# Squares, copies and warm-up matmuls ahead of the attention of a fused layer on eight cores

## The chip, the cores and the metric

The kernel runs on the eight cores of one Trainium2 chip, two dies of four cores. All cores run the same program on different rows and exchange nothing. The metric is the device time in microseconds of the slowest core, as the median of several executions. TensorE is PE in the rows, VectorE is DVE, ScalarE is ACT, GpSimd is POOL, SyncE is SP.

## The reference

One transformer layer for inputs of 4 x 1024 x 128 in f32:

```
h = layernorm(x);  16 heads of 8 channels
q = h * rotation, k = h * entangle, v = h          (per head and channel)
x = x + softmax(q k^T / sqrt(8)) v
g = layernorm(x)
x = x + ffn(g)      ffn: two ternary-weight layers (128 -> 512 -> 128), squared relu,
                    the first with a low-rank term gate * (g v^T fast_b^T u^T)
```

## The kernel before, in words

Each core takes half of one sequence as queries (512 rows) and all 1024 rows as keys. It is written engine by engine, in five blocks that run side by side and meet only at semaphores; each engine works through its block in the order in which it is written, so that order is the only scheduler.

The start, which the change touches, runs so. Two DMAs bring the rows (`load_rows`, 512 rows each), nine more the weights, among them `fast_b` and `u` (`s_fbu`). VectorE takes the statistics of each tile of 128 rows, ScalarE normalises tiles 0 to 3 (L403), VectorE tiles 4 to 7 (L747). TensorE first runs `warm_up` matmuls on a constant tile (L450, `WARM_UP[0]` of them; their result is read by nobody), waits for `fast_b` and `u`, transposes both (L464, L466, the "low-rank transposes"), runs `WARM_UP[1]` more warm-ups, and transposes the eight normalised tiles into two PSUM banks, `rows_ps[0]` and `rows_ps[1]` (L476). Then:

- ScalarE copies the first bank to `XT` (L407), squares the second (L409) and copies it (L410); VectorE squares the first half from `XT` (L804).
- VectorE makes the queries `Q0` (L806) and the first half of the keys `K0` (`first_keys(0)`, L811) of the first four heads.
- TensorE, after `WARM_UP[2]` warm-ups, sums the squares by head (L486); VectorE takes their maximum (L816); TensorE, after `WARM_UP[3]` warm-ups, spreads it to all rows (L501), and VectorE makes of it a bound of the scores and a flag (L818 to L823).
- TensorE multiplies out the low-rank weights (L504, L510) around the first scores (L495), waits for the flag, branches on it (L643; the branch is not taken here), and runs two small matmuls (L648) whose semaphore releases the first two exponentials.

From there on 64 units follow. Unit n is one exponential of 128 x 1024 scores on ScalarE (L423). TensorE makes the scores of the first four heads in f32, two units at a time (`score_quad`, L495), those of the other heads in bf16 (L565), and multiplies the exponentials with the values (`pv`, L585). In the first 16 units each pair waits in turn: exponential, scores, exponential. Six PSUM banks make the ring of scores; `rows_ps` are banks 4 and 5 of it. The feed-forward layer closes the program.

`WARM_UP = [15, 2, 2, 2]` stands at L93. Two of the lines quoted:

```
            warm_up(WARM_UP[0], o_bank)
            pe.wait_ge(s_const, 1)
            pe.wait_ge(s_fbu, 32)
            nc.tensor.transpose(bank(0)[0:RANK, 0:RANK], fb_sb[:, :], ident[0:RANK, 0:RANK])
```

Of the kernel before, what the change touches and what calls it, by code (L numbers as in the profile page):

```python
# [12 lines left out]
ACT = mybir.ActivationFunctionType  # L13
ALU = mybir.AluOpType
# [5 lines left out]
P = 128  # L20
# [69 lines left out]
W_AT = [33, 41]  # L90
FFN_T_AT = 59
FFN_H_AT = 61
WARM_UP = [15, 2, 2, 2]  # L93


def build(nc, x_in, rot, ent, fast_b, w_fc, w_proj, u_in, v_in, gate, out):
    with ExitStack() as ctx:
# [3 lines left out]
        def sem(name):  # L101
            return ctx.enter_context(nc.semaphore(name))
# [3 lines left out]
        def bank(i):  # L106
            return psum[:, HALF * i:HALF * (i + 1)]
# [114 lines left out]
        s_shifts = sem("s_shifts_of_rows")  # L222
        s_flag = sem("s_flag")
        s_wc, s_own = sem("s_w_column"), sem("s_first_heads_marked")
        s_xt, s_xc = sem("s_rows_transposed"), sem("s_rows_transposed_copied")
        s_k0, s_q0 = sem("s_first_keys"), sem("s_first_queries")
        s_ks, s_qs = sem("s_k_places"), sem("s_q_places")
        s_moved = [sem(f"s_operands_moved{g}") for g in range(1, GROUPS)]
# [163 lines left out]
        def _(act):  # L392
# [10 lines left out]
                    nc.scalar.activation(XN[:, t, :], X[:, t, :], ACT.Identity, bias=nmr[:, t:t + 1],  # L403
                                         scale=rstd[:, t:t + 1]).then_inc(s_norm[0], 1)

            act.wait_ge(s_xt, 1)
            nc.scalar.copy(XT[:, 0:OWN], rows_ps[0]).then_inc(s_xc, 1)  # L407
            act.wait_ge(s_xt, 2)
            nc.scalar.activation(squares[:, OWN:T], rows_ps[1], ACT.Square).then_inc(s_sq, 1)  # L409
            nc.scalar.copy(XT[:, OWN:T], rows_ps[1]).then_inc(s_xc, 1)  # L410
            act.wait_ge(s_lt, 1)
            nc.scalar.copy(fbT[:, :], bank(0)[0:RANK, 0:RANK])
            nc.scalar.copy(uT[:, :], o_bank[0:RANK, :]).then_inc(s_lr, 1)
# [32 lines left out]
        def _(pe):  # L446
            def warm_up(n, ps):

                for _ in range(n):
                    nc.tensor.matmul(ps, warm[:, 0:P], warm[:, :], start=True, stop=True)  # L450
# [27 lines left out]

            transpose_rows(0)
            transpose_rows(1)  # L480
            warm_up(WARM_UP[2], bank(1))

            pe.wait_ge(s_hw, 1)
            pe.wait_ge(s_sq, 2)
            for t in range(TILES):
# [10 lines left out]
                                            start=True, stop=True, tile_position=(QUAD_ROWS * h, 0))  # L496
                return last

            warm_up(WARM_UP[3], bank(1))
            pe.wait_ge(s_bound, 1)  # L500
            nc.tensor.matmul(bounds_ps, bounds[:, :].to_broadcast([P, P]), ident[:, :], start=True, stop=True).then_inc(s_bb, 1)  # L501
            pe.wait_ge(s_lw, 32)
# [10 lines left out]
            def maxima():  # L513
# [8 lines left out]
                    pe.wait_ge(m_read, step)  # L522


                pe.wait_ge(s_k0, 2)
                pe.wait_ge(s_xc, 2)
                pe.wait_ge(s_id16, 1)
                for moved in s_moved:
                    pe.wait_ge(moved, 16 * 2 * GP)
# [117 lines left out]
            for _ in range(2):  # L647
                nc.tensor.matmul(aux_ps[:, 0:P], warm[:, 0:P], warm[:, 0:P], start=True, stop=True).then_inc(s_S, 1)  # L648

            ahead = 2  # L650
            for n, (G, jt, _) in enumerate(UNITS):

                pe.wait_ge(s_E, n + 1)
                if n % 2 == 0 and ahead < QUAD_UNITS:
                    if ahead == 2:
                        pe.wait_ge(s_xc, 2)
                        pe.wait_ge(s_q0, 2)
                    if ahead == TILES:
                        pe.wait_ge(s_k0, 2)
                    score_quad(ahead // 2, Q0S).then_inc(s_S, 2)  # L660
                    ahead += 2
                if n % 2 == 1:
                    while QUAD_UNITS <= ahead < len(UNITS) and ahead <= n + BUFFERS:
                        score(ahead)
                        ahead += 1
                    other_work(n)
                    if width_of(G) == QW:
                        pv(G, jt - 1)
                    pv(G, jt)
# [44 lines left out]
        def _(dve):  # L714
# [85 lines left out]
            norm(3)  # L800
            w_by_head()

            dve.wait_ge(s_xc, 1)
            nc.vector.tensor_tensor(out=squares[:, 0:OWN], in0=XT[:, 0:OWN], in1=XT[:, 0:OWN], op=ALU.mult).then_inc(s_sq, 1)  # L804
            dve.wait_ge(s_wc, 3)
            nc.vector.tensor_scalar(Q0[:, :], XT[:, 0:OWN], w_own[:, 0:1], None, ALU.mult).then_inc(s_q0, 1)  # L806

            def first_keys(i):
                dve.wait_ge(s_xc, i + 1)
                dve.wait_ge(s_own, 2)  # L810
                nc.vector.tensor_scalar(K0[:, OWN * i:OWN * (i + 1)], XT[:, OWN * i:OWN * (i + 1)], own[:, 0:1], others[:, 0:1],  # L811
                                        ALU.mult, ALU.add).then_inc(s_k0, 1)

            first_keys(0)
            dve.wait_ge(s_sums, 1)
            nc.vector.tensor_reduce(bounds[:, :], sums_ps, AX_X, ALU.max).then_inc(s_bound, 1)  # L816
            dve.wait_ge(s_bb, 1)
            nc.vector.tensor_reduce(bmax[:, :], bounds_ps, AX_X, ALU.max).then_inc(s_bmax, 1)  # L818
            dve.wait_ge(s_bmax, 1)
# [8 lines left out]
            nc.vector.tensor_scalar(shift_part[:, :], shift_all[:, :], 1.0 / D, None, ALU.mult).then_inc(s_shifts, 1)  # L828
            dve.wait_ge(s_shifts, 1)
            nc.vector.tensor_scalar(Q0S[:, :], XT[:, 0:OWN], w_own[:, 0:1], shift_row[:, 0:1], ALU.mult, ALU.add).then_inc(s_q0, 1)  # L830
            first_keys(1)

            def split_keys():
                dve.wait_ge(s_xc, 2)
                ch.link(nc.vector.tensor_copy(KS[:, 0, :], XT[:, :]))
                dve.wait_ge(s_lt, 3)
                nc.vector.tensor_copy(low_rank[:, :, :].rearrange("p t c -> p (t c)"), o_bank).then_inc(s_lr, 1)
                ch.link(nc.vector.tensor_tensor(out=XR[:, :], in0=XT[:, :], in1=KS[:, 0, :], op=ALU.subtract))
                ch.link(nc.vector.tensor_copy(KS[:, 3, :], XR[:, :]))
                nc.vector.tensor_tensor(out=KS[:, 5, :], in0=XR[:, :], in1=KS[:, 3, :], op=ALU.subtract)  # L840
                for place, source in ((1, 0), (2, 0), (4, 3)):
                    last = nc.vector.tensor_copy(KS[:, place, :], KS[:, source, :])
                last.then_inc(s_ks, 1)
# [213 lines left out]
```

## Time and profile before

| what | us |
|---|---|
| median of 3 runs (91.95, 92.0, 92.88) | 92.0 |
| the profiled execution | 92.0 |
| its slowest core, from first to last instruction | 90.3 |
| spans of the eight cores | 88.9 to 90.3 |
| TensorE busy, of 90.3 | 78.7 (87%) |
| ScalarE busy | 71.7 (79%) |
| VectorE busy | 41.5 (46%) |

The profiled execution took 92.0 us and its slowest core's span is 90.3 us: 1.7 us lie outside the span. A row of the timeline has its start, its length, the engine, the line, the operation with output and input, and in brackets how long the engine had been idle and who ended that. PEld is the weight load of a matmul; it is issued as the matmul before it starts, so the distance of two loads is that of two matmuls. PEclk is the clock that TensorE was granted, 1.00 for 2.4 GHz and 0.50 for 1.2 GHz; the record holds no value below 1.00 in the first microseconds, where the distances of the matmuls tell the clock.

### The profile page before, as it was taken

The page shows a single profiled execution, that of the slowest core. Times are in us where ns is not written, and L with a number is a line of the kernel's source. Part 1 is how long each engine was busy: PE and PEld are TensorE (multiplying, and loading weights), DVE is VectorE, ACT ScalarE, POOL GpSimd, SP SyncE. Part 2 cuts the span into 40 slices and gives each one's busy share as a digit, 9 for nine tenths or more (in the row PEclk, how much of TensorE's full clock was granted, in tenths as well). Part 3 has the DMA queues.
Part 4 walks back from the last instruction along what each step waited for, and adds up shares of the span by engine and source line. Part 5 has one row for each costly group of instructions (what it writes and reads, how often), then busy time and mean ns, then how long its engine had stood idle before and what let it go on. Part 6 is the DMA issues. An engine that isn't in the chain of part 4 may idle for free.

```text
span 90.3 us, 1632 instructions; the slowest of 8 cores (88.9 to 90.3 us)
## 1 busy us (share of the span) xinstructions
PE 78.7 (87%) x636; PEld 29.3 (32%) x636; DVE 41.5 (46%) x120; ACT 71.7 (79%) x85; POOL 22.7 (25%) x40
## 2 busy tenths in 40 slices
PE   3999694999999987888889898899899999999960
PEld 1336263122222211121112211132255444568950
DVE  4497769999789508600000030030067035557450
ACT  4955816827888889999999999999999999707620
POOL 5866039800004999960000000000000000000030
PEclk9999999759999999999999999999999999999999
DMA  1655000003978897400000000000000000000003
GB/s 29 204 115 143 0 0 11 0 7 40 140 173 143 122 172 179 81 0 11 0 0 0 0 0 0 0 7 0 0 0 7 0 0 0 0 0 7 0 0 116
DMA packets 3898, 3.85 MB, mean 43 GB/s; under 512 B 1184, under 2 KB 2736, under 8 KB 3888
## 3 DMA queue, kind: packets, MB, share of 16 engines
q1 hardware_dynamic: 3744, 3.45, 19.3%
q10 hardware_dynamic: 144, 0.26, 1.0%
q8 instruction: 7, 0.11, 0.5%
q14 instruction: 3, 0.02, 0.1%
HBM read 1.09 MB, written 0.26 MB: 15 GB/s over the span
## 4 chain that ended last, share of the span: by engine, by line
ACT 53%; PE 39%; DVE 2%; issue 2%; DVEq 0%
ACT E L423 52%; PE psum L495 11%; PE psum L585 7%; PE psum L450 7%; PE psum L613 4%; PE psum L616 4%; PE psum L565 2%; PE psum L510 1%; PE psum L609 1%; ACT XT L407 1%; PE psum L592 1%; PE psum L466 1%; DVE warm L716 1%; PE psum L501 1%; DVE Q L806 1%
## 5 line engine op out<-in xcount | busy, mean ns | idle before, releaser
L423 ACT ACTIVATE E<-psum 128x1024 f32<-128x1024 f32 x62 | 57.8, 1087 | 4.1 <-PE psum L495 4.1
L585 PE MATMUL psum<-E,V 128*32 128x512 f32 (+1 forms) x320 | 35.4, 528 | 0.0
L565 PE MATMUL psum<-QT,KT 64*128 64x512 bf16 (+1 forms) x128 | 14.8, 324 | 4.3 <-ACT E L423 4.3
L565 PEld LDWEIGHTS psum<-QT,KT 64*128 64x128 bf16 x128 | 5.0, 93 | 23.5 <-ACT E L423 22.9
L387 POOL TENSOR_TENSOR y<-projected,X 128x256 f32<-128x256 f32 x1 | 0.7, 726 | 46.7 <-ACT projected L441 46.7
L585 PEld LDWEIGHTS psum<-E,V 128*32 128x32 f32 x320 | 7.4, 109 | 14.8 <-issue 9.5
L987 DVE COPY W<-psum 128x512 f32<-128x512 f32 x2 | 1.4, 692 | 21.2 <-PE psum L602 21.2
L495 PE MATMUL psum<-Q_with_shift,K 32*128 32x512 f32 x56 | 8.5, 680 | 2.0 <-ACT E L423 1.5
L450 PE MATMUL psum<-warm 128*128 128x512 bf16 x21 | 7.6, 517 | 1.5 <-DVE warm L716 1.5
L933 DVE COPY o_sb<-psum 128x256 f32<-128x256 f32 (+1 forms) x3 | 1.5, 513 | 9.2 <-PE psum L585 9.2
L382 POOL TENSOR_TENSOR w_above<-w_above,w_below 128x512 f32<-128x512 f32 x2 | 2.9, 1459 | 10.7 <-DVE w_below L925 10.7
L495 PEld LDWEIGHTS psum<-Q_with_shift,K 32*128 32x128 f32 x56 | 2.4, 200 | 8.3 <-ACT E L423 8.3
L616 PE MATMUL psum<-W,relu 128*128 128x128 f32 x32 | 4.2, 278 | 0.0
L613 PE MATMUL psum<-fT,W 128*128 128x256 f32 x16 | 4.2, 392 | 0.0
L450 PEld LDWEIGHTS psum<-warm 128*128 128x128 bf16 x21 | 2.5, 125 | 5.0 <-issue 3.3
L616 PEld LDWEIGHTS psum<-W,relu 128*128 128x128 f32 x32 | 3.9, 191 | 0.2
L367 POOL COPY V<-XN 128x128 f32<-128x128 f32 (+1 forms) x6 | 2.6, 484 | 4.6 <-DVE shift_all L823 4.6
L423 ACT ACTIVATE E<-psum,shift_all 128x1024 f32<-128x1024 f32 x2 | 2.1, 1110 | 1.8 <-PE psum L648 1.8
L968 DVE TENSOR_TENSOR w_fc<-w_fc,low_rank 128x512 f32<-128x512 f32 x1 | 1.7, 1743 | 3.6 <-POOL w_fc L384 3.6
L613 PEld LDWEIGHTS psum<-fT,W 128*128 128x128 f32 x16 | 2.8, 190 | 0.9 <-issue 0.6
L353 POOL TENSOR_TENSOR rstd<-var,neg_half 128x2 f32<-128x2 f32 x4 | 2.7, 700 | 1.1 <-DVE var L736 1.1
L429 ACT ACTIVATE relu<-psum 128x512 f32<-128x512 f32 x1 | 0.6, 598 | 2.9 <-PE psum L613 2.9
(126 smaller groups left out, 81.6 us busy)
## 6 DMA issues: line engine op xcount, KB each, us to landing
KT<-KS SPq DMA_DIRECT2D x6, 256.0 KB, 4.7
QT<-QS SPq DMA_DIRECT2D x6, 128.0 KB, 4.3
X<-in_x ACTq DMA_DIRECT2D x1, 256.0 KB, 3.5
X<-in_x SPq DMA_DIRECT2D x1, 256.0 KB, 3.3
w_fc<-in_L_ffn_w_fc SPq DMA_DIRECT2D x1, 256.0 KB, 3.7
w_proj<-in_L_ffn_w_proj SPq DMA_DIRECT2D x1, 256.0 KB, 4.6
out<-y SPq DMA_DIRECT2D x2, 128.0 KB, 2.0
u_sb<-in_L_ffn_u SPq DMA_DIRECT2D x1, 32.0 KB, 4.6
```

The lines of the kernel that those rows point to most:

```text
L353: nc.gpsimd.tensor_tensor(out=rstd[:, tiles], in0=var[:, tiles], in1=neg_half[:, 0:STEP], op=ALU.pow).then_inc(s_rstd, 1)
L367: last = nc.gpsimd.tensor_copy(V[:, :, HG * g:HG * (g + 1), :][:, :, slots, at:at + D], channels)
L382: nc.gpsimd.tensor_tensor(out=o, in0=x, in1=z, op=op).then_inc(s_step, 1)
L423: nc.scalar.activation(E[:, n % SLOTS, :, :].rearrange("p k n -> p (k n)"), psum[:, HALF * first:HALF * (first + BANKS)], ACT.Exp, bias=sh ...
L450: nc.tensor.matmul(ps, warm[:, 0:P], warm[:, :], start=True, stop=True)
L495: last = nc.tensor.matmul(score_bank(n, bk), K0[rows, P * jt:P * (jt + 1)], queries[rows, :], start=True, stop=True, tile_position=(QUAD_R ...
L565: last = nc.tensor.matmul(score_bank(n, bk)[:, width * i:width * (i + 1)], KT[rows, x, P * jt:P * (jt + 1)], QT[rows, x, P * tiles[0]:P * ...
L585: last = nc.tensor.matmul(o_bank[VW * h:VW * (h + 1), columns], V[:, jt, HG * g + h, :], E[:, n % SLOTS, bk, width * i:width * (i + 1)], s ...
L613: return nc.tensor.matmul(ps, W1[:, P * c:P * (c + 1)], fT[:, f, :], start=True, stop=True)
L616: return nc.tensor.matmul(ps, relu2[:, f, c, P * t:P * (t + 1)], W2[:, c, :], start=c == 0, stop=c == HC - 1)
L933: nc.vector.tensor_copy(o_sb[r % 2][:, 0:width], o_bank[:, P * tiles[0]:P * tiles[0] + width]).then_inc(s_ev, 1)
L968: wc.link(nc.vector.tensor_tensor(out=wfc[:, :, :], in0=wfc[:, :, :], in1=low_rank[:, :, :], op=ALU.add))
```

## The change

ScalarE squares both halves out of PSUM, one behind the other, and then copies the second half; VectorE copies the first half out of PSUM, behind ScalarE's square of the same bank. The first half of `K0` is made in two pieces: the 128 columns that the first scores read, and the other 384 behind the maximum. `s_xc` becomes two semaphores. On TensorE the first run of warm-ups has 9 instead of 15, the run behind the low-rank transposes 5 instead of 2, the two ahead of the sums go, and 5 warm-ups are added behind the branch, into `rows_ps[0]`, with a wait for both copies.

```
-WARM_UP = [15, 2, 2, 2]
+WARM_UP = [9, 5, 2, 5]
...
-            act.wait_ge(s_xt, 1)
-            nc.scalar.copy(XT[:, 0:OWN], rows_ps[0]).then_inc(s_xc, 1)
-            act.wait_ge(s_xt, 2)
-            nc.scalar.activation(squares[:, OWN:T], rows_ps[1], ACT.Square).then_inc(s_sq, 1)
-            nc.scalar.copy(XT[:, OWN:T], rows_ps[1]).then_inc(s_xc, 1)
+            for i in range(2):
+                act.wait_ge(s_xt, i + 1)
+                nc.scalar.activation(squares[:, OWN * i:OWN * (i + 1)], rows_ps[i], ACT.Square).then_inc(s_sq, 1)
+            nc.scalar.copy(XT[:, OWN:T], rows_ps[1]).then_inc(s_xc[1], 1)
...
             transpose_rows(0)
             transpose_rows(1)
-            warm_up(WARM_UP[2], bank(1))
...
-            warm_up(WARM_UP[3], bank(1))
+            warm_up(WARM_UP[2], bank(1))
             pe.wait_ge(s_bound, 1)
...
             for _ in range(2):
                 nc.tensor.matmul(aux_ps[:, 0:P], warm[:, 0:P], warm[:, 0:P], start=True, stop=True).then_inc(s_S, 1)
+            pe.wait_ge(s_xc[0], 1)
+            pe.wait_ge(s_xc[1], 1)
+            warm_up(WARM_UP[3], rows_ps[0])
...
-            dve.wait_ge(s_xc, 1)
-            nc.vector.tensor_tensor(out=squares[:, 0:OWN], in0=XT[:, 0:OWN], in1=XT[:, 0:OWN], op=ALU.mult).then_inc(s_sq, 1)
+            dve.wait_ge(s_sq, 1)
+            nc.vector.tensor_copy(XT[:, 0:OWN], rows_ps[0]).then_inc(s_xc[0], 1)
             dve.wait_ge(s_wc, 3)
+            dve.wait_ge(s_xc[0], 1)
             nc.vector.tensor_scalar(Q0[:, :], XT[:, 0:OWN], w_own[:, 0:1], None, ALU.mult).then_inc(s_q0, 1)
...
-            first_keys(0)
+            first_keys(0, slice(0, P))
             dve.wait_ge(s_sums, 1)
             nc.vector.tensor_reduce(bounds[:, :], sums_ps, AX_X, ALU.max).then_inc(s_bound, 1)
+            first_keys(0, slice(P, OWN))
...
-            first_keys(1)
+            first_keys(1, slice(OWN, T))
```

On TensorE, from its first instruction to the spreading of the bound; `warm` is the warm-up's operand, `fb_sb` and `u_sb` are the low-rank weights, `XN` the normalised rows. Before:

```order
L450 MATMUL psum<-warm 128x512 x15
L464 MATMUL psum<-ident,fb_sb 16x16
L466 MATMUL psum<-ident,u_sb 16x128 x4
L450 MATMUL psum<-warm 128x512 x2
L471 ISA
L476 MATMUL psum<-ident,XN 128x128 x8
L450 MATMUL psum<-warm 128x512 x2
L486 MATMUL psum<-w_abs_by_head,squares 128x16 x8
L450 MATMUL psum<-warm 128x512 x2
L501 MATMUL psum<-ident,bounds 128x128
```

On TensorE at the same place, after:

```order
L449 MATMUL psum<-warm 128x512 x9
L463 MATMUL psum<-ident,fb_sb 16x16
L465 MATMUL psum<-ident,u_sb 16x128 x4
L449 MATMUL psum<-warm 128x512 x5
L470 ISA
L475 MATMUL psum<-ident,XN 128x128 x8
L483 MATMUL psum<-w_abs_by_head,squares 128x16 x8
L449 MATMUL psum<-warm 128x512 x2
L498 MATMUL psum<-ident,bounds 128x128
```

Six warm-ups have gone from ahead of the low-rank transposes, three more stand between these and the transposes of the rows, and none between those and the sums.

On TensorE behind the branch, after; before, the row of five warm-ups is not there:

```order
L640 UNCONDITIONAL_BRANCH
L645 MATMUL psum<-warm 128x128 x2
L449 MATMUL psum<-warm 128x512 x5
L492 MATMUL psum<-Q_with_shift,K 128x512 x4
L582 MATMUL psum<-E,V 32x512 x4
```

The five stand between the two matmuls that release the first exponentials and the second scores.

On VectorE, from the copy of the first half to the maximum over all rows, after; `Q` and `K` are the queries and keys of the first heads, `bounds` the maximum of the sums. Before, the first row is a product `squares<-XT`, the two `K` rows are one of 128x512 ahead of `bounds`:

```order
L804 COPY XT<-psum 128x512
L807 TENSOR_SCALAR Q<-XT,w_of_first_heads 128x512
L812 TENSOR_SCALAR K<-XT,of_first_heads,of_other_heads 128x128
L816 TENSOR_REDUCE bounds<-psum 128x1
L812 TENSOR_SCALAR K<-XT,of_first_heads,of_other_heads 128x384
L819 TENSOR_REDUCE bound_of_scores<-psum 128x1
```

Three quarters of the first keys now stand behind the maximum.

## Rows read from the trace of the kernel before

**Rows 1.** Spans and mean granted clock of three of the eight cores
```profile
core 2: 88.9 us, clock 1.000
...
core 4: 89.0 us, clock 1.000
...
core 7: 90.3 us, clock 0.981
```

**Rows 2.** The chain that ended last, core 7: start us, us, what
```profile
1.53 5.86 PE psum L450 x15
...
11.39 0.49 PE psum L501 x2
...
14.40 1.12 ACT E L423
...
32.23 35.96 ACT E L423 x39
```

**Rows 3.** Timeline of core 7, weight loads of the first warm-ups
```profile
4.07 0.15 PEld L450 LDWEIGHTS psum<-warm 128*128 128x128 bf16 x1 [0.28 <-issue]
4.50 0.15 PEld L450 LDWEIGHTS psum<-warm 128*128 128x128 bf16 x1 [0.28 <-issue]
...
6.58 0.32 PEld L450 LDWEIGHTS psum<-warm 128*128 128x128 bf16 x2 [0.23 <-issue]
```

**Rows 4.** Timeline of core 2, TensorE and ScalarE
```profile
1.53 6.36 PE L450 MATMUL psum<-warm 128*128 128x512 bf16 x15 [1.53 <-DVE warm L716]
...
16.04 1.14 PE L495 MATMUL psum<-Q_with_shift,K 32*128 32x512 f32 x8 [1.21 <-ACT E L423]
...
14.87 2.12 ACT L423 ACTIVATE E<-psum,shift_all 128x1024 f32<-128x1024 f32 x2 [1.81 <-PE psum L648]
```

**Rows 5.** Timeline of core 4, TensorE
```profile
1.53 4.83 PE L450 MATMUL psum<-warm 128*128 128x512 bf16 x15 [1.53 <-DVE warm L716]
6.65 0.17 PE L464 MATMUL psum<-ident,fb_sb 16*16 16x16 f32 x1 [0.28 <-DMA u_sb<-in_L_ffn_u]
```

**Rows 6.** Timeline of core 7, the issue of the load of `u`, then the DMA list
```profile
2.64 0.42 SPq L300 DMA_DIRECT2D u_sb<-in_L_ffn_u  x1
...
u_sb<-in_L_ffn_u SPq DMA_DIRECT2D x1, 32.0 KB, 4.6
```

**Rows 7.** Timeline of core 7, TensorE from the low-rank transposes on
```profile
7.36 0.17 PE L464 MATMUL psum<-ident,fb_sb 16*16 16x16 f32 x1
7.46 0.60 PE L466 MATMUL psum<-ident,u_sb 128*16 128x128 f32 x4
7.90 0.59 PE L450 MATMUL psum<-warm 128*128 128x512 bf16 x2
8.33 1.04 PE L476 MATMUL psum<-ident,XN 128*128 128x128 f32 x8
...
15.56 1.14 PE L495 MATMUL psum<-Q_with_shift,K 32*128 32x512 f32 x8 [1.21 <-ACT E L423]
```

**Rows 8.** Windows of cores 0 and 2: stretch, length, busy (instructions) by engine, PEclk
```profile
16.70:20.10 3.40, 3.40 (x20) 0.81 (x16) 3.33 (x4) 2.21 (x3) 1.37 (x2) 0.50 0.02 5
...
16.70:20.10 3.40, 3.40 (x32) 0.76 (x24) 3.33 (x5) 2.75 (x4) 1.93 (x2) 1.00 0.02 5
```

**Rows 9.** Timeline of core 7, VectorE ahead of the bound, the sums, and a copy
```profile
9.59 0.69 DVE L804 TENSOR_TENSOR squares<-XT 128x512 bf16<-128x512 f32 x1 [0.80 <-ACT XT L407]
10.20 0.48 DVE L806 TENSOR_SCALAR Q<-XT,w_of_first_heads 128x512 f32<-128x512 f32 x1
10.43 0.34 PE L486 MATMUL psum<-w_abs_by_head,squares 128*128 128x16 bf16 x8 [0.63 <-DVE squares L804]
10.59 0.54 DVE L811 TENSOR_SCALAR K<-XT,of_first_heads,of_other_heads 128x512 f32<-128x512 f32 x1
11.05 0.28 DVE L816 TENSOR_REDUCE bounds<-psum 128x1 f32<-128x128 f32 x1
14.74 0.69 DVE L837 COPY low_rank<-psum 128x512 f32<-128x512 f32 x1
```

More of the change, by code:

```diff
@@ L224, in build @@
         s_wc, s_own = sem("s_w_column"), sem("s_first_heads_marked")
-        s_xt, s_xc = sem("s_rows_transposed"), sem("s_rows_transposed_copied")
+        s_xt, s_xc = sem("s_rows_transposed"), [sem(f"s_rows_transposed_copied{i}") for i in range(2)]
         s_k0, s_q0 = sem("s_first_keys"), sem("s_first_queries")
@@ L522, in made @@
                     pe.wait_ge(m_read, step)
-                pe.wait_ge(s_k0, 2)
-                pe.wait_ge(s_xc, 2)
+                pe.wait_ge(s_k0, 3)
+                pe.wait_ge(s_xc[1], 1)
                 pe.wait_ge(s_id16, 1)
@@ L648, in _ @@
                 nc.tensor.matmul(aux_ps[:, 0:P], warm[:, 0:P], warm[:, 0:P], start=True, stop=True).then_inc(s_S, 1)
+            pe.wait_ge(s_xc[0], 1)
+            pe.wait_ge(s_xc[1], 1)
+            warm_up(WARM_UP[3], rows_ps[0])
             ahead = 2
@@ L655, in _ @@
                     if ahead == 2:
-                        pe.wait_ge(s_xc, 2)
                         pe.wait_ge(s_q0, 2)
                     if ahead == TILES:
-                        pe.wait_ge(s_k0, 2)
+                        pe.wait_ge(s_k0, 3)
                     score_quad(ahead // 2, Q0S).then_inc(s_S, 2)
@@ L801, in _, with first_keys @@
             w_by_head()
-            dve.wait_ge(s_xc, 1)
-            nc.vector.tensor_tensor(out=squares[:, 0:OWN], in0=XT[:, 0:OWN], in1=XT[:, 0:OWN], op=ALU.mult).then_inc(s_sq, 1)
+            dve.wait_ge(s_sq, 1)
+            nc.vector.tensor_copy(XT[:, 0:OWN], rows_ps[0]).then_inc(s_xc[0], 1)
             dve.wait_ge(s_wc, 3)
+            dve.wait_ge(s_xc[0], 1)
             nc.vector.tensor_scalar(Q0[:, :], XT[:, 0:OWN], w_own[:, 0:1], None, ALU.mult).then_inc(s_q0, 1)
-            def first_keys(i):
-                dve.wait_ge(s_xc, i + 1)
+            def first_keys(i, tokens):
+                dve.wait_ge(s_xc[i], 1)
                 dve.wait_ge(s_own, 2)
-                nc.vector.tensor_scalar(K0[:, OWN * i:OWN * (i + 1)], XT[:, OWN * i:OWN * (i + 1)], own[:, 0:1], others[:, 0:1],
-                                        ALU.mult, ALU.add).then_inc(s_k0, 1)
-            first_keys(0)
+                nc.vector.tensor_scalar(K0[:, tokens], XT[:, tokens], own[:, 0:1], others[:, 0:1], ALU.mult, ALU.add).then_inc(s_k0, 1)
+            first_keys(0, slice(0, P))
             dve.wait_ge(s_sums, 1)
             nc.vector.tensor_reduce(bounds[:, :], sums_ps, AX_X, ALU.max).then_inc(s_bound, 1)
+            first_keys(0, slice(P, OWN))
             dve.wait_ge(s_bb, 1)
@@ L830, in _ @@
             nc.vector.tensor_scalar(Q0S[:, :], XT[:, 0:OWN], w_own[:, 0:1], shift_row[:, 0:1], ALU.mult, ALU.add).then_inc(s_q0, 1)
-            first_keys(1)
+            first_keys(1, slice(OWN, T))
             def split_keys():
-                dve.wait_ge(s_xc, 2)
+                dve.wait_ge(s_xc[1], 1)
                 ch.link(nc.vector.tensor_copy(KS[:, 0, :], XT[:, :]))
```

## The prediction

> **What bounds the kernel now.** Read the cores first: core 7 is the slowest with 90.3 us at a mean clock of 0.981, while cores 2 and 4 end at 88.9 and 89.0 us with 1.000 [rows 1]. So the time is that of a core whose TensorE clock fell, and the change has to be followed core by core. Then the chain of core 7: from 32.23 us on ScalarE's exponentials run one behind the other for 35.96 us, 39 of them, so whatever comes late before that comes late at the end, us for us [rows 2]. Ahead of it the chain runs through TensorE from 1.53 us and reaches the first exponential at 14.40 us [rows 2].
>
> Two stretches are low in clock. The first is the start: the weight loads of the first warm-ups follow each other at 0.43 us (4.07, 4.50), which for 512 columns is 1.2 GHz, and the last ones of core 7 at half of that (a pair in 0.32 us at 6.58) [rows 3]. The clock rises at a different moment in each core though all start at 1.53 us: the same 15 warm-ups take 4.83 us in core 4 and 6.36 us in core 2 [rows 4, 5]. Fifteen at 0.427 us would last 6.4 us, so core 2 needed nearly all of them at the low level; what TensorE had done there before it rose was to run without a gap. The second is behind the branch: TensorE waits 1.21 us for the first exponential [rows 7], and after it the clock of some cores is at 0.50 for 3.4 us (core 0, 16.7 to 20.1: 20 matmuls) while core 2 keeps 1.00 and does 32 in the same stretch [rows 8]. Core 2 had the same wait of 1.21 us, only half a microsecond later, at 16.04 [rows 4].
>
> **The change part by part**, against the profiled execution's own 92.0 us, which equals the median of the runs: span 90.3 plus 1.7 outside.
>
> *Squares and copies.* In core 7 VectorE's square starts at 9.59 and the maximum at 11.05, 1.46 us later; the sums wait for that square [rows 9]. After: VectorE copies out of PSUM (0.69 us for this form, L837), now waits for the end of it, makes Q0 (0.39 to the next start) and a quarter of the keys (0.46 to the next start, so 0.12): 1.20 us, with the handover some 1.25. The sums no longer wait for VectorE but for ScalarE's second square. Gain 0.2 us; at least 0, if ScalarE's second square is late, at most 0.35, three quarters of the keys' 0.46. The other 384 columns lie beside L501 (0.49 us in the chain [rows 2]) and cost 0; without that cover they would cost 0.35.
>
> *Filler behind the branch.* Five warm-ups fill the 1.21 us of waiting: at the high level 5 x 0.215 = 1.08 us (two took 7.90 to 8.33, [rows 7]), so they end before the exponential and cost nothing; at the low level 5 x 0.43 = 2.15, which is 0.9 too long, and the second scores queue behind them. The copies they wait for are long done. What they buy is the fall: from first exponential to end core 7 took 90.3 - 14.40 = 75.9 us, core 2 without a fall 88.9 - 14.87 = 74.03 [rows 1, 2, 4]. Gain up to 1.87 us in core 7. In cores 2 and 4 there is nothing to gain.
>
> *Fewer warm-ups at the start.* This is the term on which I disagree with the edit. Nine at the low level end at 1.53 + 9 x 0.427 = 5.37 us. `u` lands at 2.64 + 4.6 = 7.24 us in core 7 [rows 6]; in core 4 TensorE waited for it until 6.65 [rows 5]. So TensorE, which was busy without a gap until its clock rose, now stands still for 1.3 to 1.9 us. A core whose clock has risen by then (core 4) has lost nothing yet; core 7 rose at about 6.5, core 2 later still, and they reach the gap at the low level. What follows in core 7:
> - low-rank transposes, 7.36 to 7.90 now, 0.54 us [rows 7]; at the low level up to 1.08;
> - five warm-ups instead of two, in front of the row transposes on the same queue: 5 x 0.43 = 2.15 at the low level instead of 0.43;
> - so the row transposes start at 7.24 + 1.08 + 2.15 = 10.47 instead of 8.33 [rows 7]: 2.1 us late. With the high level: 7.24 + 0.54 + 1.08 = 8.86, 0.5 us late, since five warm-ups behind `u` are more than two even then.
>
> How long the low level then lasts no row shows; both ends: not at all beyond the warm-ups (0 more), or until the first exponential. The chain from L501 at 11.39 to 14.40 is 3.0 us of TensorE work [rows 2], the four transposes that ScalarE waits for are half of the 1.04 us of the eight [rows 7], 0.5, so at half clock up to 3.5 us more. In the fallen stretch the clock came back while TensorE was busy without a gap (3.40 of 3.40 us [rows 8]); here TensorE waits for ScalarE's squares and VectorE's maximum, which speaks for staying low some way into the chain. I take the transposes, the sums (0.34 [rows 9]) and L501 as low, 0.5 + 0.3 + 0.5 = 1.3 us, and high from the first scores on. The nearest row is the fallen stretch: the low level does not end at once but after 3.4 us.
>
> The skill has a rule against this term: Trainium skill, "TensorE: Matmul & The Clock Gate", section "What's actually happening", says that low is the default state which activity releases, that the moment differs from run to run of one kernel, and that the cost of the ramp is under 1% of a typical span. By 1% the whole clock loss of the start would be at most 0.9 us, and the sum would come out near the third case below. The moments of rows 4 and 5 agree with the first two parts; the third no run here shows for a start with a gap in it.
>
> *Sum for core 7:* 90.3 - 0.2 - 1.87 + 2.1 + 1.3 = 91.6, plus 1.7 = **93.3 us**. Other cores: those that have risen before 5.4 us keep to about 89; those like core 2 or 0 gain less behind the branch and lose the same at the start. One such core in eight is enough, since the slowest counts.
>
> **The rivals.**
>
> *The two clocks cancel.* The low level ends with the five warm-ups, the row transposes run high: 90.3 - 0.2 - 1.87 + 2.1 = 90.3, time 92.0. For it: five warm-ups and five transposes without a gap are what the clock rose on before. Against: they begin only when `u` has landed, and from row transposes on there are waits.
>
> *The clock holds at the start; faster.* Nine warm-ups are enough, or the gap does no harm: core 7 90.3 + 0.5 - 0.2 - 1.87 = 88.7; cores 2 and 4 lose only the 0.2, so the slowest is 89.0 - 0.2 = 88.8, time 90.5. For it: cores 2 and 4 crossed a wait of 1.21 us without falling. Against: core 2 needed nearly 15 gapless warm-ups; and what decides is the core that rises last.
>
> *Worse than forecast.* The low level lasts through the filler and the scores: 2.1 + 3.5 for the start, filler 0.9 too long, no gain behind the branch since the scores are as slow as in the fallen stretch: 90.3 - 0.2 + 5.6 + 0.9 = 96.6, time 98.3. It decides from the point where the flag comes and TensorE is still low. A branch of the forecast, not its likeliest size.
>
> *The filler does not hold the clock* (it falls all the same): forecast or cancelling case plus 1.87. For it: the clock fell in cores with the work ahead of the wait nearly as dense. Against: of 1.21 us only 0.1 stays idle.
>
> **How the numbers follow.** A difference under 1% (0.9 us) can hardly be told from none by a measurement of this kernel. Forecast with its worse branch: 0.46, from 92.9 to 98.3, all slower. Cancelling: 0.31, from 91.1 to 92.9, within 1%. The clock holds: 0.23, about 90.5, faster. The range leaves out the worst of the forecast and the edge of the fast case: 90.4 to 95.8; the forecast's own is 92.9 to 95.8. Faster 0.23, same 0.31, slower 0.46.
>
> **What would show it.** Right: in several cores the weight loads of the five warm-ups behind the low-rank transposes follow at 0.43 us; a gap on TensorE between about 5.4 us and the landing of `u`; the first exponential of the slowest core at 17 us or later; behind the branch the clock at 1.00. The squares' term: from the start of VectorE's copy to its maximum 1.2 to 1.3 us instead of 1.46. The forecast is wrong if the row transposes of every core start by 9 us at the high level (then the third case holds), or if they start late but the first exponential of the slowest core stands at 16.5 us or before (then the two clocks cancel).

## The result and the profile after

The changed kernel takes 95.05 us (median of 4 runs, 94.23 to 95.17) against 92.13 us; the ratio is 1.0253 with a 95% interval of 1.0131 to 1.0375. The forecast was 93.3 us, slower. The ratios leave out runs in which several cores of one die were long at a low clock; in these kernels a low clock is the very loss that is looked at, so that a ratio can lie below the quotient of the medians, and both are given.

The profiled execution took 95.0 us, 93.3 of them the span of core 0. The cores, with their spans and the mean granted clock of TensorE, to be read beside [rows 1]:

```profile
core 0: 93.3 us, clock 1.000
core 1: 93.0 us, clock 0.945
core 2: 91.1 us, clock 1.000
core 3: 89.1 us, clock 1.000
core 4: 91.6 us, clock 0.961
core 5: 88.6 us, clock 1.000
core 6: 92.8 us, clock 0.960
core 7: 89.6 us, clock 1.000
```

There is no single loss to look for. Core 0 is the slowest at a mean clock of 1.000, core 1 nearly as slow at 0.945, and cores 3, 5 and 7 are as fast as before. The eight cores have to be read in three sorts.

*Core 0: the start.* Its TensorE, from the first warm-ups to the second scores (start, length, line, operation, count, idle time before and what ended it), the counterpart of [rows 4, 5, 7]:

```profile
1.53 4.02 PE L449 MATMUL psum<-warm 128*128 128x512 bf16 x9 [1.53 <-DVE warm L716]
7.80 0.18 PE L463 MATMUL psum<-ident,fb_sb 16*16 16x16 f32 x1 [2.25 <-DMA u_sb<-in_L_ffn_u]
7.91 1.02 PE L465 MATMUL psum<-ident,u_sb 128*16 128x128 f32 x4
8.73 2.34 PE L449 MATMUL psum<-warm 128*128 128x512 bf16 x5
10.86 1.91 PE L475 MATMUL psum<-ident,XN 128*128 128x128 f32 x8
...
15.68 1.87 PE L492 MATMUL psum<-Q,K 32*128 32x512 f32 x8
...
18.48 1.24 PE L449 MATMUL psum<-warm 128*128 128x512 bf16 x5
```

The nine warm-ups end at 5.55, `u` arrives 2.25 us later, and everything up to the scores runs at half speed: the four low-rank transposes take 1.02 us instead of 0.60, the five warm-ups 2.34, the first scores 1.87 instead of 1.14. The weight loads of the five stand 0.42 us apart, the lower of the two levels:

```profile
9.16 0.15 PEld L449 LDWEIGHTS psum<-warm 128*128 128x128 bf16 x1 [0.28 <-issue]
9.58 0.15 PEld L449 LDWEIGHTS psum<-warm 128*128 128x128 bf16 x1 [0.28 <-issue]
```

The chain of core 0 that ended last (start, length, what), beside [rows 2]:

```profile
2.65 5.01 DMA u_sb<-in_L_ffn_u
...
8.94 2.13 PE psum L449 x5
11.07 1.72 PE psum L475 x8
...
18.69 1.12 ACT E L422
```

The load of `u` is on the chain, the first exponential stands at 18.69 instead of 14.40 us, and from it to the end are 93.3 - 18.69 = 74.61 us.

*Cores 1, 4 and 6: a fall further on.* Core 1 had risen in time and crossed its gap of 0.78 us ahead of `u` without harm: its five warm-ups are fast. It fell behind the sums:

```profile
6.12 0.17 PE L463 MATMUL psum<-ident,fb_sb 16*16 16x16 f32 x1 [0.78 <-DMA u_sb<-in_L_ffn_u]
6.66 1.24 PE L449 MATMUL psum<-warm 128*128 128x512 bf16 x5
...
10.54 0.34 PE L483 MATMUL psum<-w_abs_by_head,squares 128*128 128x16 bf16 x8 [0.78 <-ACT squares L408]
...
12.53 2.09 PE L492 MATMUL psum<-Q,K 32*128 32x512 f32 x8
...
16.43 2.34 PE L449 MATMUL psum<-warm 128*128 128x512 bf16 x5
18.70 2.09 PE L492 MATMUL psum<-Q_with_shift,K 32*128 32x512 f32 x8
```

The same core in a window (stretch, length, busy time of the engines, granted clock behind them):

```profile
12.00:14.00 2.00, 2.00 (x11) 0.97 (x11) 1.79 (x9) 0.36 (x1) 1.00 (x3) 0.50 0.00 0
```

Core 4 is of the same kind. Core 6 pays twice: its five warm-ups take 2.34 us as in core 0, its sums are fast again (0.34 us), and then it falls like core 1.

*Cores 2, 3, 5 and 7: the clock holds, and something else waits.* Core 7 is at its first exponential at 14.40 as before, keeps the clock, and still needs 89.6 - 14.40 = 75.2 us to its end, where the two unfallen cores of before needed 74.03 and 74.25. (Core 2 has the low start besides, 2.34 us for the five, and is at the high level again by its sums.) Core 7's second scores, TensorE and then the weight loads beside it:

```profile
15.56 1.13 PE L492 MATMUL psum<-Q_with_shift,K 32*128 32x512 f32 x7
17.44 0.69 PE L492 MATMUL psum<-Q_with_shift,K 32*128 32x512 f32 x1 [0.74 <-issue]
...
17.44 0.18 PEld L492 LDWEIGHTS psum<-Q_with_shift,K 32*128 32x128 f32 x1 [1.57 <-issue]
```

Seven of the eight matmuls go at 15.56; the eighth comes 1.88 us after the first, waiting for no semaphore ("issue"). The list of transfers of that core in the window 14.6 to 15.6 us shows what arrives meanwhile, one packet of instructions on that queue, at 14.98, 0.9 us behind the first matmul after the branch (14.07):

```profile
q8 instruction: 1, 0.02, 5.7%
```

*The squares.* VectorE of core 7, beside [rows 9]:

```profile
9.59 0.69 DVE L804 COPY XT<-psum 128x512 f32<-128x512 f32 x1 [0.59 <-ACT squares L408]
10.39 0.49 DVE L807 TENSOR_SCALAR Q<-XT,w_of_first_heads 128x512 f32<-128x512 f32 x1
10.79 0.34 DVE L812 TENSOR_SCALAR K<-XT,of_first_heads,of_other_heads 128x128 f32<-128x128 f32 x1
11.05 0.28 DVE L816 TENSOR_REDUCE bounds<-psum 128x1 f32<-128x128 f32 x1
```

From the copy to the maximum 0.80 + 0.40 + 0.26 = 1.46 us, to the hundredth what it was, and the maximum starts at 11.05 in both kernels.

### The profile page after: what moved, and what is told of

Read it like the earlier page. It is cut to its first block, busy times and chain, and to the rows that moved or that the text cites. A ratio compares the mean times of both kernels' runs of the same rounds, so it can differ in the third digit from the quotient of the medians.

```text
span 93.3 us, 1636 instructions; the slowest of 8 cores (88.6 to 93.3 us)
## 1 busy us (share of the span) xinstructions
PE 80.6 (86%) x636; PEld 30.6 (33%) x636; DVE 41.5 (44%) x121; ACT 71.8 (77%) x85; POOL 21.7 (23%) x40
## 4 chain that ended last, share of the span: by engine, by line
ACT 52%; PE 35%; DMA 5%; SPq 2%; issue 1%; DVE 0%; DVEq 0%
ACT E L422 51%; PE psum L492 11%; DMA u_sb<-in_L_ffn_u 5%; PE psum L582 4%; PE psum L610 4%; PE psum L613 4%; PE psum L449 3%; PE psum L475 2%; PE psum L562 2%; PE psum L465 1%; PE psum L507 1%; SPq L298 1%; PE psum L606 1%; ACT squares L408 1%; PE psum L589 1%
## 5 line engine op out<-in xcount | busy, mean ns | idle before, releaser
L582 PE MATMUL psum<-E,V 128*32 128x512 f32 (+1 forms) x320 | 33.9, 516 | 0.0
L449 PE MATMUL psum<-warm 128*128 128x512 bf16 x21 | 8.6, 569 | 1.5 <-DVE warm L716 1.5
L408 ACT ACTIVATE squares<-psum 128x512 bf16<-128x512 f32 x2 | 1.2, 597 | 4.3 <-PE psum L475 4.3
```

Of the source, the lines that this page charges most:

```text
L408: nc.scalar.activation(squares[:, OWN * i:OWN * (i + 1)], rows_ps[i], ACT.Square).then_inc(s_sq, 1)
L582: last = nc.tensor.matmul(o_bank[VW * h:VW * (h + 1), columns], V[:, jt, HG * g + h, :], E[:, n % SLOTS, bk, width * i:width * (i + 1)], s ...
```

## The experiments

Each kernel was timed with the kernel before on the same chip. The table gives, from the profiled execution of each, the range over the eight cores of the first exponential's start and of the time from it to the core's end; the last column counts the cores, over all runs, with a mean granted clock of 0.97 or less (one fall behind the branch alone reads 0.98).

| kernel | median us | ratio (95%) | first exponential | from it to the end | cores at 0.97 or less |
|---|---|---|---|---|---|
| before | 91.9 to 92.2 | 1 | 13.91–14.87 | 74.03–75.90 | 19 of 512 |
| changed | 95.05 | 1.0253 (1.0131–1.0375) | 13.64–18.69 | 74.61–76.38 | 10 of 32 |
| start undone | 94.38 | 1.0173 (1.0106–1.0241) | 14.18–17.18 | 74.98–75.92 | 22 of 48 |
| start alone | 93.51 | 1.0149 (1.0101–1.0197) | 14.48–16.89 | 74.01–75.46 | 5 of 48 |
| filler alone | 93.23 | 1.0053 (0.9988–1.0119) | 13.99–15.57 | 75.17–76.77 | 1 of 48 |
| squares alone | 92.06 | 0.9986 (0.9933–1.0039) | 13.91–14.87 | 73.99–75.56 | 3 of 48 |
| two put back | 94.48 | 1.0227 (1.0171–1.0282) | 14.51–16.51 | 75.10–76.62 | 0 of 48 |
| filler, block moved | 95.47 | 1.0374 (1.0329–1.0420) | 15.78–17.68 | 73.86–76.03 | 16 of 48 |
| block alone | 94.97 | 1.0331 (1.0298–1.0365) | 13.90–14.86 | 77.80–78.44 | 47 of 48 |
| gap filled | 92.73 | 1.0079 (1.0046–1.0111) | 14.42–15.46 | 74.07–75.54 | 6 of 64 (4 of them in one run) |
| gap alone | 93.00 | 1.0094 (1.0069–1.0119) | 13.80–15.66 | 73.89–75.80 | 8 of 96 |
| filler, block later | 90.95 | 0.9848 (0.9800–0.9896) | 13.70–14.86 | 74.06–74.43 | 0 of 48 |
| changed, block later | 95.06 | 1.0113 (1.0052–1.0174) | 14.75–19.34 | 73.87–75.66 | 32 of 104 |
| block later alone | 92.05 | 1.0011 (0.9982–1.0039) | 13.86–14.62 | 73.84–76.38 | 5 of 96 |

### Start undone

```
-WARM_UP = [9, 5, 2, 5]
+WARM_UP = [15, 2, 2, 5]
```

> The changed kernel with its fifteen warm-ups ahead of the low-rank transposes back and two in front of the row transposes (15, 2, 2, 5 instead of 9, 5, 2, 5); the two between row transposes and sums stay away, the five behind the branch stay. Theory (the gap between the ninth warm-up and the landing of u makes or keeps the low level): the first exponential comes at 13.6 to 14.9 us in every core, as before, the two warm-ups' weight loads stand at 0.21 us after a short wait for u, and the time is 90.5 to 91.8 us. Rival (the two warm-ups missing between the row transposes and the sums let the clock fall there, as cores 1 and 4 of the changed kernel did): several cores still show 0.50 between 11 and 20 us, the filler at 0.43 us apiece, and the time is 92.5 to 94 us. Whatever the clock, the last of the eight matmuls of the second scores waits for instructions in unfallen cores, 0.2 to 0.8 us.

The theory that the start is the whole loss falls: 94.38 us. The rival holds, though 0.4 us above its time, with six cores of eight fallen in the front and their first exponentials at 15.6 to 17.2 us. In the two cores that kept the clock the last matmuls of the second scores wait 0.46 and 1.01 us with issue as the cause. Core 5, the counterpart of core 1 above, met the sums at the high level and the first scores at the low one:

```profile
10.80 0.34 PE L483 MATMUL psum<-w_abs_by_head,squares 128*128 128x16 bf16 x8 [0.78 <-ACT squares L408]
...
13.03 2.09 PE L492 MATMUL psum<-Q,K 32*128 32x512 f32 x8
...
16.93 2.34 PE L449 MATMUL psum<-warm 128*128 128x512 bf16 x5
```

### Start alone

```
-WARM_UP = [15, 2, 2, 2]
+WARM_UP = [9, 5, 2, 2]
```

> The kernel before with 9, 5, 2, 2 warm-ups instead of 15, 2, 2, 2: the start alone, all else as it was. Theory (the gap ahead of u costs the clock until the first scores): 94 to 96 us, the slowest core's first exponential at 17 to 19 us, five warm-ups at 0.43 us in at least three cores. Rival (the start is nothing by itself, the changed kernel's loss comes from the places behind it): 92 to 92.6 us, first exponentials at 14 to 15 us.

93.51 us, 1.4 us over the kernel before; the rival falls. The theory's place is right, its sizes are too large: 93.51 lies under its 94, the latest first exponential, 16.89, under its 17. Four cores have the five warm-ups at 0.43 us (0, 1, 4 and 6), and all four are at the high level again from the sums on. Core 4 shows the forecast's mechanism with nothing else beside it, and how far the low level reaches when the two warm-ups ahead of the sums are still there: through the row transposes, while the first scores are fast again.

```profile
7.31 0.18 PE L464 MATMUL psum<-ident,fb_sb 16*16 16x16 f32 x1 [1.76 <-DMA u_sb<-in_L_ffn_u]
7.42 1.02 PE L466 MATMUL psum<-ident,u_sb 128*16 128x128 f32 x4
8.23 2.34 PE L450 MATMUL psum<-warm 128*128 128x512 bf16 x5
10.37 1.92 PE L476 MATMUL psum<-ident,XN 128*128 128x128 f32 x8
...
14.62 1.14 PE L495 MATMUL psum<-Q,K 32*128 32x512 f32 x8
```

### Filler alone

```
+            pe.wait_ge(s_xc, 2)
+            warm_up(5, rows_ps[0])
+
             ahead = 2
```

> The kernel before with five more matmuls on the warm-up operand behind the branch (into the first bank of the transposed rows, behind a wait for both copies), nothing else. Theory of the forecast (the filler takes away the clock fall, 1.87 us in the cores that had it): every core at 1.00 from 15 us on, 90.2 to 90.6 us. Second theory (the ten more instructions bring the wait for the next block of instructions into the second scores, 0.5 to 1.1 us): every core at 1.00 from 15 us on, but the last matmuls of the second scores come 0.4 to 1.2 us late with the wait shown as issue, first exponential to end 74.6 to 75.2 us, 90.8 to 91.5 us. Rival (the filler doesn't hold the clock): 0.50 behind the filler in several cores, 92 us or more.

The filler does hold the clock: of the 48 cores 7 have a mean clock under 0.99, against 57 of 88 in the kernel before, timed beside it. But no core gains by it, since each needs at least 75.17 us from the first exponential to the end. The second theory has the place right and the time too low (93.23; the two runs with every core at 1.00 took 92.15 and 92.23). Core 3 shows that the filler itself is short enough and that the wait is inside the scores, behind five of the eight:

```profile
13.85 1.24 PE L450 MATMUL psum<-warm 128*128 128x512 bf16 x5
15.22 1.13 PE L495 MATMUL psum<-Q_with_shift,K 32*128 32x512 f32 x5
17.02 1.12 PE L495 MATMUL psum<-Q_with_shift,K 32*128 32x512 f32 x3 [0.67 <-issue]
```

### Squares alone

The changed kernel with the warm-ups of before, at their places, and no filler:

```
-WARM_UP = [9, 5, 2, 5]
+WARM_UP = [15, 2, 2, 2]
...
+            warm_up(WARM_UP[2], bank(1))
             pe.wait_ge(s_hw, 1)
...
-            warm_up(WARM_UP[2], bank(1))
+            warm_up(WARM_UP[3], bank(1))
             pe.wait_ge(s_bound, 1)
...
-            pe.wait_ge(s_xc[0], 1)
-            pe.wait_ge(s_xc[1], 1)
-            warm_up(WARM_UP[3], rows_ps[0])
```

> The changed kernel's squares, copies, keys in two pieces and split semaphores with the warm-ups of before (15, 2, 2, 2, at the places they had) and no filler. The forecast put this part at 0.2 us less. Theory after the trace of the changed kernel: VectorE's copy to maximum takes 1.46 us as before (the query product waits for the copy's own semaphore, and a piece of the first keys stands ahead of the maximum), so 92.1 within 0.3 us, same clock falls as before in most cores. Rival: first exponentials 0.2 us earlier and 91.9 us or less.

92.06 us, no difference. In core 7 the copy starts at 10.05 and the maximum at 11.52, 1.47 us.

### Two put back

```
             transpose_rows(1)
+            warm_up(2, bank(1))
+
             pe.wait_ge(s_hw, 1)
```

> The changed kernel with two warm-ups put back between the row transposes and the sums (9, 5, then 2, 2, and 5 behind the branch). Theory, from the runs so far (three separate costs: the start some 1.4 us of the slowest core, the missing two a clock fall between 11 and 20 us worth 1 to 3.5 us in the cores that have it, the shifted instruction block 1.1 us in every core against 1.2 us won by the filler): no core shows the filler at 0.43 us any more unless it never rose at the start, first exponential to end 74.7 to 75.6 us in all cores, first exponentials up to 17 us, 93.3 to 94.3 us. Rival (the two back change nothing, the falls of cores 1, 4 and 6 come from the start): 94.8 to 95.3 us with three or more cores at 0.96 or below.

The clock column decides for the theory: 0 of 48 cores at 0.97 or less, 10 of 32 without the two. No first exponential is later than 16.51 us. The time, 94.48, is 0.2 above the theory's range, and the interval lies inside that of the changed kernel, so that by time alone the two kernels are not told apart. Core 3 needs 76.62 us from its first exponential on, more than the theory allows (75.6).

### Filler, block moved

The wait shown as issue was suspected to be the load of the next block of instructions. In front of the row transposes stands a directive that lets the next instruction begin a block of 256 slots, and how many slots follow to the branch's target sets where the next border falls. (The target is where the program goes on behind the body of the branch, which is skipped here.) The filler alone, with that start set at slot 196 of a block:

```
-            pe.addr_align(FETCH_BLOCK, offset=0, max_nops=0)
+            pe.addr_align(FETCH_BLOCK, offset=196, max_nops=0)
```

> The filler alone (the kernel before plus five matmuls behind the branch) with the whole of TensorE's program from the row transposes on set 60 instruction slots lower against the blocks in which it is loaded, so that by count the border that stood inside the second scores falls into the fourth scores. No instruction is added on the path. Theory (the wait shown as issue inside the second scores is the load of the next block, and it ate the filler's gain): no issue wait in the second scores, first exponential to end 73.9 to 74.4 us in every core at 1.00 instead of 75.2 to 75.6, 90.7 to 91.4 us. Rival (the filler itself delays the second scores, the issue wait only shows it): first exponential to end stays at 75 us or more and the time within 0.5 us of the 92.2 to 93.2 of the filler alone.

The wait left the second scores and came back at a place that neither theory had: in front of the two matmuls that release the first exponentials, 2.75 to 3.34 us in five cores and 0.9 to 1.1 in cores 1, 3 and 4. Core 0:

```profile
17.29 0.40 PE L648 MATMUL psum<-warm 128*128 128x128 bf16 x2 [2.98 <-issue]
```

So the time was missed, 95.47 us, but the part that tells the theories apart came out: in cores 1 and 3, which keep the clock, 73.92 and 73.86 us from the first exponential to the end, with the filler in place. The filler delays nothing. The wait follows the arrival of a packet of instructions; the times stand in the last section.

### Block alone

The kernel before, no filler, the start at slot 10:

```
-            pe.addr_align(FETCH_BLOCK, offset=0, max_nops=0)
+            pe.addr_align(FETCH_BLOCK, offset=10, max_nops=0)
```

> The kernel before, without any filler, with the same program set 10 slots higher, so that by count the border falls behind five of the eight matmuls of the second scores instead of into the first product with the values. Theory: the last matmuls of the second scores wait with issue as the cause in every core, first exponential to end 74.8 to 75.6 us in cores that keep the clock (74.0 to 74.25 before), 92.6 to 93.4 us. Rival (the border costs nothing by itself): 92.1 within 0.3 us, 74.0 to 74.3 us in cores that keep the clock.

Ten slots cost 3.3%, more than the theory had. The wait came where it was put, and behind it the clock fell in every core of the profiled execution, and in 47 of 48 over all runs to 0.97 or less. The filler alone has the wait at the same place, behind five of the eight, and only 1 of its 48 cores is at 0.97 or less: what keeps the clock there is the filler. Core 2, and a window of it:

```profile
16.03 1.13 PE L495 MATMUL psum<-Q_with_shift,K 32*128 32x512 f32 x5 [1.21 <-ACT E L423]
17.91 2.07 PE L495 MATMUL psum<-Q_with_shift,K 32*128 32x512 f32 x3 [0.76 <-issue]
...
18.00:22.00 4.00, 4.00 (x15) 0.83 (x18) 3.90 (x8) 1.94 (x2) 0.62 (x1) 0.50 0.01 4
```

### Gap filled

```
-WARM_UP = [15, 2, 2, 2]
+WARM_UP = [15, 5, 2, 2]
```

> The kernel before with 15, 5, 2, 2 warm-ups instead of 15, 2, 2, 2: the five in front of the row transposes as in the changed kernel, but no gap ahead of the low-rank transposes. Theory (the gap costs the clock, the five cost nothing at the high level since the row transposes wait for the rows at that time in most cores): 91.9 to 92.5 us, the five at 0.21 to 0.25 us in every core. Rival (the five warm-ups themselves are the cost of the start): 93.2 us or more, as with 9, 5, 2, 2.

92.73 us, between the two. The five are fast, but they are not free: where the first fifteen end late, the row transposes have their rows already and stand behind them, 1.24 us of warm-ups instead of 0.59 (core 2, first exponential at 15.46):

```profile
1.53 6.30 PE L450 MATMUL psum<-warm 128*128 128x512 bf16 x15 [1.53 <-DVE warm L716]
...
8.32 1.24 PE L450 MATMUL psum<-warm 128*128 128x512 bf16 x5
9.40 1.04 PE L476 MATMUL psum<-ident,XN 128*128 128x128 f32 x8
```

### Gap alone

```
-WARM_UP = [15, 2, 2, 2]
+WARM_UP = [9, 2, 2, 2]
```

> The kernel before with 9, 2, 2, 2 warm-ups: the gap ahead of the low-rank transposes without the five in front of the row transposes. With 15, 5, 2, 2 the five cost 0.8% of the time (0.65 us more of warm-ups at the high level, first exponentials up to 15.46 us), with 9, 5, 2, 2 the sum was 1.5%. Theory (the gap sets the low level, the five then cost 2.34 instead of 0.59 us, 1.75 us): without the five the low level still stands in most cores through the low-rank transposes and the row transposes, first exponentials up to 15.7 us, 92.2 to 93.0 us. Rival (without the five nothing brings the level up again, so that it lasts to the first scores and beyond): first exponentials of 16 us and more, 93.5 to 95 us.

93.00 us and first exponentials up to 15.66 us: both numbers of the theory come out, at their upper ends, and the rival's do not. Its "most cores" does not: only core 6 runs the low-rank transposes at the low level, and it is the slowest.

```profile
7.46 1.02 PE L466 MATMUL psum<-ident,u_sb 128*16 128x128 f32 x4
8.28 1.06 PE L450 MATMUL psum<-warm 128*128 128x512 bf16 x2
```

Cores 4 and 7 run these transposes at the high level (0.60 us) and lose that level behind them; in core 7, whose gap was 2.29 us, the two warm-ups already take 0.97 us instead of 0.59. The other five stay high up to the first scores. The gap costs 0.9% and the five warm-ups 0.8%; together, in the start alone, they cost 1.5%.

### Filler, block later

```
-            pe.addr_align(FETCH_BLOCK, offset=0, max_nops=0)
-
...
             transpose_rows(1)
+            pe.addr_align(FETCH_BLOCK, offset=0, max_nops=0)
...
+            pe.wait_ge(s_xc, 2)
+            warm_up(5, rows_ps[0])
```

> The filler alone (the kernel before plus five matmuls behind the branch), with the directive that starts a new block moved from in front of the row transposes to behind them, so that the block of the branch's target still follows the running one, and by count the border stands 43 slots behind the target instead of 26, behind the first product with the values. Theory (the issue wait in the second scores is the load of the next block, asked for at the branch and usable some 3.3 us later): no issue wait ahead of the third scores and none at the branch, first exponential to end 73.9 to 74.4 us at 1.00 in every core, 90.4 to 91.2 us. Rival: the block of the target, asked for only when the new block is entered, is not there at the branch: an issue wait of 0.5 us or more ahead of the two matmuls that release the first exponentials, 92 us or more.

90.95 us, 1.5% under the kernel before and the fastest of all; no core of the 48 has a mean clock under 0.99. The border fell a few slots earlier than counted, into the first product with the values (1.77 us instead of 1.06 in core 2), where ScalarE has an exponential in hand:

```profile
16.02 1.14 PE L494 MATMUL psum<-Q_with_shift,K 32*128 32x512 f32 x8
17.09 1.77 PE L584 MATMUL psum<-E,V 128*32 128x512 f32 x8
```

### Changed, block later

The same move of the directive in the changed kernel.

> The changed kernel as it is, with the same move of the directive (border by count 47 slots behind the target instead of 30). Theory: cores that keep the clock show 73.9 to 74.4 us from the first exponential to the end instead of 74.6 to 75.2; the start and the clock falls of the front stay, so the first exponential of the slowest core stays at 16.5 to 18.7 us, and the time is 93.2 to 94.3 us. Rival (the loss of the changed kernel has nothing to do with the border): 94.8 to 95.3 us.

The cores that keep the clock do reach 73.87 to 74.61 us, but the time stays at 95.06 us: the slowest core is one whose clock was low in the front (core 5: first exponential at 19.34 us), and what the others win does not count. In the other twelve runs the slowest core has a mean clock of 0.943 to 0.962, lower than one fall behind the branch makes it (0.98). That is the sign of a fall further on, as in core 1 of the changed kernel; no trace of these runs shows its place, but most likely the missing two, more than the start, set the time there. On the time the theory falls, and the rival's 94.8 to 95.3 comes out, though its reason does not; the ratio of 1.0113 rests on two of the 13 runs (93.50 and 93.18 us).

### Block later alone

The directive moved in the kernel before, without filler.

> The kernel before with the directive alone moved behind the row transposes, no filler: which of the two edits of the version at 90.95 us brings the gain. Theory (the filler keeps the clock, the place of the border only lets that be seen): four to seven cores still fall to 0.98 behind the branch, with the second scores or the product behind them at the low level, first exponential to end 75.0 to 75.9 us there and 73.9 to 74.2 elsewhere, 91.7 to 92.3 us. Rival (the wait for the block inside the first product was what let the clock fall in the kernel before, so that the border alone is the gain): every core at 1.00 without a filler, 90.6 to 91.2 us.

92.05 us: no gain without the filler. Six of the eight cores fall as before, core 1 with second scores of 2.09 us. The gain of 90.95 us is the filler's, and the border decides whether it arrives.

## Why the prediction came out as it did

*The start* was the right place, and the working down to the row transposes holds: from the landing of `u` (2.65 + 5.01 = 7.66) to the row transposes of core 0 at 10.86 are 3.20 us, in the prediction 10.47 - 7.24 = 3.23. Start alone shows it by itself in four cores of eight, gap alone in one. The Trainium skill, "TensorE: Matmul & The Clock Gate", section "What's actually happening", puts the cost of the ramp at under 1% of a typical span. Core 0 does not fit that: from the first low-rank transpose to the row transposes it takes 10.86 - 7.80 = 3.06 us at the low level, core 7 of the same execution 8.32 - 6.70 = 1.62 us at the high one, and these 1.44 us alone are 1.5% of its span.

*The sum,* core 0 now against core 7 before, in the prediction's terms. Row transposes 10.86 - 8.33 = 2.5 late (2.1 forecast; `u` landed 0.4 later). From there to the first exponential 18.69 - 10.86 = 7.83 instead of 6.07, so 1.76 more (1.3, less 0.2 of the squares, forecast). From the first exponential on 74.61 instead of 75.9, so 1.29 less (1.87 forecast). 90.3 + 2.53 + 1.76 - 1.29 = 93.3, the measured span; the forecast's 91.6 lacked 0.4, 0.7 and 0.6 us in these three. Core 7 itself, for which the sum was made, had risen this time and paid nothing at the start; core 0 took its place, which the prediction had allowed for.

*Luck.* That 95.05 us lies inside the forecast's 92.9 to 95.8 is in part luck, for the terms did not come out one by one. The start, forecast at 2.1 + 1.3 = 3.4 us, costs 1.4 by itself; with the two warm-ups ahead of the sums still there, no core of the profiled execution was low beyond the row transposes and those two. The filler's gain of 1.87 us came to 1.29 in core 0 and to none where it was alone (93.23 us), and a loss without a term came in. In two of the four executions the slowest core (93.4 us) had a mean clock of 0.960, so that a recorded fall, which core 0 does not have, was part of its time.

*The squares* is a term that failed: 0 instead of 0.2. The copy's successor waits for the copy's own semaphore, 0.80 us from start to start where 0.69 was taken, and the quarter of the keys costs 0.26 instead of 0.12. The prediction gave 0 as the lower end only for a late square of ScalarE; it was VectorE's own queue.

*The filler's 1.87* was mis-sized twice. It is the difference of the longest fallen core; fallen cores of before mostly need 75.2 to 75.4 us, so a fall costs 1.2 us. And the filler brought its own price, which the prediction had at nothing since the filler ends before the exponential. That part is true (filler, block moved). What it did not look at is that ten instructions more behind the branch (five matmuls with their weight loads), and four fewer ahead of it, shift the border of the blocks of instructions out of the first product into the second scores.

*A step without a term:* the two warm-ups that go from ahead of the sums. The prediction counted what they cost and not what stood there without them. Cores at the high level, 1 and 4 since before the gap and 6 since its sums, fell behind the sums and reached the filler at the low level, where it is 0.9 us too long, as worked out; the prediction's sign "behind the branch the clock at 1.00" fails in these three. Start undone against filler alone, which differ in these two and the squares alone (and the squares change neither time nor clock), have 22 of 48 and 1 of 48 cores at 0.97 or less. With the two go four slots of the program as well, but the border that these move lies behind the branch, and the falls come ahead of it. That the missing two are the cause of the falls is shown in both directions, by start undone and by two put back: with them TensorE waits at most 0.40 us ahead of the sums (two put back), without them 0.78 to 0.83 (changed kernel). Why just this place loses the clock, when the 1.21 us behind the branch are the longer wait, and why cores 2, 3, 5 and 7 keep it with the same waits, was not taken apart.

*The rivals.* "The two clocks cancel" falls with a first exponential at 18.69 us, "the clock holds at the start" with the warm-ups at 0.43 us in cores 0, 2 and 6, and "the filler does not hold the clock" with the versions in which it does. Of the worse branch a part came true, the low level through filler and scores, but in cores 1, 4 and 6, which fell late, and with 93.0 us instead of 96.6 in core 1. Core 5 of the changed kernel with the block later shows that branch whole, low from the start through the filler (2.34 us) and the second scores (2.09), with 95.0 us.

## What to carry to other kernels

A matmul on dummy data has three effects that have to be priced apart: the time it takes, the clock it keeps for what follows, and the slots it occupies in the program; here removing two cost the clock, and adding five won it only once the border of the block was out of the way. Where a wait is shown as issue shortly behind a branch, count the instructions from the branch's target and move the border to a place where the engine has time in hand before judging the edit. On eight cores, compare first exponential and rest core by core: a part that helps seven cores is worth nothing while the eighth is slow for another reason.

## What the runs showed of the hardware

A block of instructions comes late behind a branch. In core 7 of the changed kernel one packet of instructions (0.02 MB) moves at 14.98, and the waiting weight load starts at 17.44, 2.5 us after it. With the start of the program shifted (filler, block moved) the wait stands at the branch's target and follows the packet there too. In cores 0 and 2 the packet moves at 14.70 and 14.66, and TensorE goes on at 17.29 and 17.09; in cores 1 and 3 it moves at 12.80 and 13.04, and TensorE goes on at 15.45 and 15.81. From packet to instruction these are 2.4 to 2.8 us in either pair, though the waits shown are 2.98 and 3.34 against 1.01 and 1.11 us. The Trainium skill, "Runtime: NRT & Kernel Launch", section "Instruction fetch mechanics", says that the program is streamed in blocks of 256 instructions, the next one loaded while the current one runs, that crossing a border is mostly hidden, and that a taken branch out of the loaded window stalls until the target's block is there. The traces agree on the branch (0.91 to 3.34 us at its target in filler, block moved); the first border behind it was not hidden here: 0.2 to 1.0 us of idle TensorE in the second scores, and with the clock that falls on it 3.3% of the time (block alone). Why the packet of the shifted program moves ahead of the branch in some cores and behind it in others stays open.

The granted clock of the windows does not show the start. Core 0 of the changed kernel, the stretch of its five warm-ups at 0.43 us apiece:

```profile
8.73:11.07 2.34, 2.34 (x7) 1.04 (x6) 0.08 (x1) 0.00 (x0) 0.00 (x0) 1.00 0.06 17
```

It reads 1.00 for matmuls at the lower level, and the core's mean reads 1.000. Falls after the first rise are recorded, as in core 1; whether a core has risen yet is to be read from the distance of its weight loads.
